# Maxima of two heads in one VectorE instruction, and two score banks in place of three

## The edit

Scores have two banks in place of three. A maximum buffer is two banks wide and there are two of them (four banks in place of three). A unit is now a block for two heads: TensorE writes one head into each half, and one VectorE instruction reduces both. The 44 units computed ahead of the loop become 22.

```diff
--- before.py
+++ after.py
@@ -439,7 +439,8 @@
 
 
 
-    BR, XR, PR = 3, 3, 3
+    BR, XR, PR = 2, 2, 3
+    HP = HG // 2
     STRIPS = [slice(n * HD, (n + 1) * HD) for n in range(P // HD)]
     ROWM = 3 * HD
     PIECES = 6
@@ -457,10 +458,10 @@
 
 
 
-        return [(s, c, t, j, b) for t in range(TC) for j in range(HG) for b in range(c + 1)]
+        return [(s, c, t, h, b) for t in range(TC) for h in range(HP) for b in range(c + 1)]
 
     NMX = 2 * sum(len(units(0, c)) for c in range(NC))
-    AHEAD = 44
+    AHEAD = 22
     BEFORE = (units(0, 0) + units(0, 1))[:AHEAD]
     TODO = [x for s in range(3) for c in range(NC) for x in units(s, c)][AHEAD:AHEAD + NMX]
     PLAN = [[] for _ in ROUND]
@@ -472,7 +473,7 @@
         for n, x in enumerate(todo):
             at = first + n * (end - first) // len(todo)
             PLAN[at].append(x)
-            if x[2:] == (TC - 1, HG - 1, x[1]):
+            if x[2:] == (TC - 1, HP - 1, x[1]):
                 ROWS_AT[at + 1].append(x[:2])
                 assert s == 2 or at + 1 < START[x[:2]]
 
@@ -531,7 +532,7 @@
         down_scale = sb("down_scale", [P, PW], F16)
         down_lo = sb("down_lo", [P, PW], F32R)
         sc_ps = [ctx.enter_context(nc.psum_tensor(f"sc_ps{n}", [P, C], F32)) for n in range(BR)]
-        mx_ps = [ctx.enter_context(nc.psum_tensor(f"mx_ps{n}", [P, C], F32)) for n in range(XR)]
+        mx_ps = [ctx.enter_context(nc.psum_tensor(f"mx_ps{n}", [P, 2, C], F32)) for n in range(XR)]
         y_ps = ctx.enter_context(nc.psum_tensor("y_ps", [P, C], F32))
         sum_ps = ctx.enter_context(nc.psum_tensor("sum_ps", [P, C], F32))
 
@@ -808,12 +809,12 @@
             def maxima(todo, units_before, chunks_before):
 
                 chunks = 0
-                for n, (s, c, t, j, b) in enumerate(todo):
+                for n, (s, c, t, h, b) in enumerate(todo):
                     dve.wait_ge(mx_ready, units_before + n + 1)
-                    nc.vector.reduce_max(max_part[:, t * HG + j, b:b + 1],
-                                         mx_ps[mx_bank[0] % XR][:, 0:bank_width(c, t, b)], X).then_inc(mx_free, 1)
+                    nc.vector.reduce_max(max_part[:, t * HG + 2 * h:t * HG + 2 * h + 2, b],
+                                         mx_ps[mx_bank[0] % XR][:, :, 0:bank_width(c, t, b)], X).then_inc(mx_free, 1)
                     mx_bank[0] += 1
-                    if (t, j, b) == (TC - 1, HG - 1, c):
+                    if (t, h, b) == (TC - 1, HP - 1, c):
 
 
                         dve.wait_ge(mx_free, units_before + n + 1 + MX0 + XR)
@@ -866,18 +867,20 @@
 
             def unit_scores(x, bank, free):
 
-                s, c, t, j, b = x
+                s, c, t, h, b = x
                 w = bank_width(c, t, b)
                 q0 = c * C + t * P
 
                 pe.wait_ge(mx_free, free)
-                for n, strip in enumerate(STRIPS):
-                    last = nc.tensor.matmul(mx_ps[bank][strip, 0:w], q_st[s % 2][0:ROWM, j, q0 + n * HD:q0 + (n + 1) * HD],
-                                            k_st[s % 2][0:ROWM, j, b * C:b * C + w], start=True, stop=(b < c),
-                                            tile_position=(0, n * HD))
-                if b == c:
+                for half in range(2):
+                    j = 2 * h + half
                     for n, strip in enumerate(STRIPS):
-                        last = nc.tensor.matmul(mx_ps[bank][strip, w - P:w], keep["identb"][:, strip],
+                        last = nc.tensor.matmul(mx_ps[bank][strip, half, 0:w],
+                                                q_st[s % 2][0:ROWM, j, q0 + n * HD:q0 + (n + 1) * HD],
+                                                k_st[s % 2][0:ROWM, j, b * C:b * C + w], start=True, stop=(b < c),
+                                                tile_position=(0, n * HD))
+                    for n, strip in enumerate(STRIPS if b == c else []):
+                        last = nc.tensor.matmul(mx_ps[bank][strip, half, w - P:w], keep["identb"][:, strip],
                                                 keep["mask_qk"][:, :], start=False, stop=True, tile_position=(0, n * HD))
                 last.then_inc(mx_ready, 1)
 
```

## The computation

```python
h = layernorm(x) * (1 + ca) + sa
q, k, v = heads(h @ w_qkv + b_qkv)
attn = einsum("bhqd,bhkd->bhqk", q, k) / sqrt(32)
attn = softmax(where(causal, attn, -inf), axis=-1)
y = einsum("bhqk,bhkd->bhqd", attn, v)
x = x + ga * (y @ w_out + b_out)
# then a gated feed-forward layer with 4-bit weights
```

## Where the time went without the edit

| what | us |
|---|---|
| time, median of 3 runs | 1212.56 (1210.74 to 1213.63) |
| profiled execution | 1211.61 |
| span of the profile | 1210.0 |
| TensorE matmul busy | 1051.4 (87%) |
| VectorE busy | 888.4 (73%) |
| ScalarE busy | 559.1 (46%) |
| GpSimd busy | 266.0 (22%) |
| maxima on VectorE, 684 instructions | 386.2 |
| exponentials on ScalarE, 640 instructions | 305.8 |

### Its profile

How to read it: one execution, slowest core, us unless ns; L and a number is a source line. 1 busy time by engine, 2 the same in 40 slices (tenths; PEclk the granted TensorE clock), 3 DMA queues, 4 the chain that set the end, 5 groups by cost and what they waited for, 6 DMA issues and landing times. The chain is left out here.

```text
span 1210.0 us, 32861 instructions
## 1 busy us (share of the span) xinstructions
PE 1051.4 (87%) x12440; PEld 583.2 (48%) x12440; DVE 888.4 (73%) x1520; ACT 559.1 (46%) x1054; POOL 266.0 (22%) x249
## 2 busy tenths in 40 slices
PE   1899995999999999898999999936989898899896
PEld 1777772443444444444434445433555455355453
DVE  6655565899779876599888886537787887877864
ACT  3122210555765667555666667603334434524532
POOL 3000001100232101100033111020522633443344
PEclk9999997799999999899999999968999999999998
DMA  7333247431123501132012521042001201100000
GB/s 261 130 113 113 94 141 170 108 81 46 41 63 99 129 17 35 43 85 76 15 59 77 124 74 35 2 148 105 1 1 35 70 1 35 47 22 0 13 23 35
DMA packets 46100, 83.72 MB, mean 69 GB/s; under 512 B 3586, under 2 KB 23554, under 8 KB 45826
## 3 DMA queue, kind: packets, MB, share of 16 engines
q1 hardware_dynamic: 36452, 50.66, 14.5%
q0 software_dynamic: 5328, 21.11, 5.7%
q10 hardware_dynamic: 4176, 9.97, 2.3%
HBM read 57.86 MB, written 23.86 MB: 68 GB/s over the span
## 5 line engine op out<-in xcount | busy, mean ns | idle before, releaser
L813 DVE TENSOR_REDUCE max_part<-mx_ps 128x1 f32<-128x512 f32 (+3 forms) x684 | 386.2, 599 | 112.5 <-PE mx_ps L875 58.2
L764 ACT ACTIVATE prob<-sc_ps 128x512 f32<-128x512 f32 (+3 forms) x640 | 305.8, 533 | 195.0 <-PE sc_ps L942 111.1
L875 PE MATMUL mx_ps<-k_st,q_st 96*32 96x512 f16 (+3 forms) x2736 | 248.1, 359 | 32.2 <-DVE max_part L813 18.2
L1404 DVE SCALAR_TENSOR_TENSOR gu<-d_ps,sc,gu 128x512 f32<-128x512 f32 x264 | 191.0, 747 | 66.2 <-PE d_ps L1538 62.6
L942 PE MATMUL sc_ps<-q_st,k_st 97*32 97x512 f16 (+3 forms) x2560 | 190.4, 351 | 12.9 <-ACT q_st L741 5.4
L875 PEld LDWEIGHTS mx_ps<-k_st,q_st 96*32 96x32 f16 x2736 | 79.3, 96 | 177.6 <-DVE max_part L813 110.5
L964 PE MATMUL y_ps<-prob,v_g 128*32 128x512 f32 (+3 forms) x1280 | 148.1, 531 | 2.7 <-ACT y L753 2.3
L976 PE MATMUL sum_ps<-prob,ones 128*32 128x512 f32 (+3 forms) x1280 | 146.9, 527 | 1.4 <-issue 1.4
L1253 ACT ACTIVATE gu<-a_ps,sc 128x512 f32<-128x512 f32 x88 | 60.5, 688 | 159.5 <-PE a_ps L1538 133.3
L1537 PE MATMUL d_ps<-h_hi_c,w_gu 128*128 128x512 f16 x264 | 102.6, 389 | 22.4 <-DVE gu L1404 21.5
L942 PEld LDWEIGHTS sc_ps<-q_st,k_st 97*32 97x32 f16 x2560 | 71.9, 97 | 73.8 <-ACT prob L764 25.3
(11 more groups left out here) (150 smaller groups left out, 1500.5 us busy)
## 6 DMA issues: line engine op xcount, KB each, us to landing
packed<-in_packed POOLq DMA_DIRECT2D x24, 352.0 KB, 3.5
qk_parts<-qs SPq DMA_DIRECT2D x32, 256.0 KB, 2.1
mod_w<-in_wmod ACTq DMA_DIRECT2D x6, 1024.0 KB, 6.9
k_st<-qk_parts SPq DMA_DIRECT2D x12, 512.0 KB, 4.9
q_st<-qk_parts SPq DMA_DIRECT2D x12, 512.0 KB, 5.0
v_g<-v_rows SPq DMA_DIRECT2D x5, 1024.0 KB, 5.7
xs<-in_x SPq DMA_DIRECT2D x4, 1024.0 KB, 7.0
v_rows<-vf SPq DMA_DIRECT2D x16, 256.0 KB, 2.1
```

Source lines behind the costliest of these rows:

```text
L764: nc.scalar.activation(prob[:, at % PR, j, lo(c, k):C], sc_ps[entry[0] % BR][:, lo(c, k):C], ACT.Exp).then_inc(prob_ready, 1)
L813: nc.vector.reduce_max(max_part[:, t * HG + j, b:b + 1], mx_ps[mx_bank[0] % XR][:, 0:bank_width(c, t, b)], X).then_inc(mx_free, 1)
L875: last = nc.tensor.matmul(mx_ps[bank][strip, 0:w], q_st[s % 2][0:ROWM, j, q0 + n * HD:q0 + (n + 1) * HD], k_st[s % 2][0:ROWM, j, b * C:b * ...
L1404: nc.vector.scalar_tensor_tensor(out=gu[:, o % 2, s, :], in0=d_ps[n % DB][:, :], scalar=sc_gu[:, s * IT + o, k:k + 1], in1=gu[:, o % 2, s, :],
```

## Measured

Change in run time: +1.3%.

The changed kernel takes 1229.9 us (1227.89 to 1230.16, 4 runs) against 1213.1 us of the kernel before in the same comparison: a ratio of 1.0131, 95% interval 1.011 to 1.0152. It is slower by 16.8 us; faster was forecast. The profiled execution took 1230.16 us, its span is 1228.6 us.

The account below looks back on a forecast made before the run. In the loop TensorE was taken as busiest, VectorE next and level with it in dense stages; before the loop VectorE alone set the pace. 1212.6 - 18 + 13 gave about 1207 us, range 1190 to 1227.

Parts of the forecast that it names:

- a gain of 18 us: Whole kernel: 3.3 us before the loop, 11 us in the dense stages and 4 us of scattered waits.
- a cost of 13: Loss of the third score bank: 0.8 us for each of 16 chunks, 13 us.
- A maximum instruction has 149 ns of its own: VectorE's maxima: 1.04 ns a column plus 149 ns each; 342 fewer instructions save 51 us, most of it off the path.
- Ahead of the loop VectorE alone sets the pace: Maxima computed before the attention loop: 22 fewer instructions at 149 ns each gain 3.3 us.
- The dense stages: First 21 of 80 steps of each round, VectorE and TensorE level: 11 of 17 us gained.
- scattered waits: Waits for maxima outside the dense stages and the opening: 4 us gained.
- The third score bank costs 0.8 us in each of 16 chunks: Scores wait for the exponential two before, one exponential (598 ns) later than now: 13 us in all.
- the places named: Where the later release is uncovered: a chunk's start, where ScalarE copies two banks out, and the four row copies.
- weight-load waits: Weight loads at chunk starts and row copies already wait for exponentials 11.2 us in 200 us, hidden so far.
- The strongest way to the other side: Score writes delayed in most steps, 0.15 us in each of 160, 24 us more: about 1231 us; no separate chance given.
- the later release: With two score banks, a score is written only after the exponential two before it, one exponential (598 ns) later.

## Review

### Why the prediction was wrong

The prediction added up a gain of 18 us and a cost of 13 to 1207 us, faster than before; the changed kernel takes 1229.9 us, slower by 16.8.

**The main cause.** The change takes away the third score bank, and that costs 17 us. With two score banks and nothing else changed the kernel took 1229.8 us in place of 1212.7, which is already the time of the changed kernel (1229.9). The third bank had bridged the row copies: once for each of 16 chunks ScalarE copies four rows of maxima out of a score bank, 2.4 us in a row. With two banks, TensorE's waits for these copies rise from 5.4 to 19.5 us. Given a bank of their own, so that they held none of the two, the kernel took 1221.3 us: half of the loss was the bank they hold. Much of the other half shows as 12.6 us of waits for exponentials (0.9 before), and 11.3 of these 12.6 us end within 0.7 us after a row copy: those exponentials stood behind the copies on ScalarE. On a page of the Trainium skill, Perfetto Trace Analysis, section Identifying Performance Opportunities, the same gap repeating on the engine that should be saturated is called a possible sign that there is too little SBUF or PSUM for the next tile; the trace of the changed kernel agrees, with 16 gaps of up to 1.5 us before scores.

**What the rest of the change did.** Four maximum banks in place of three gave 9.5 us back (1220.3 with two score banks and four single maximum banks). Reading two heads at once took that away again: 7.4 us in the maxima ahead of the loop (the changed kernel with single maxima there took 1222.5), and 2.2 us in the loop, which is near what these runs can resolve. 17.1 - 9.5 + 7.4 + 2.2 = 17.2 us, against the 16.8 that the change cost; since the runs follow one another from the kernel before to the changed one, this sum must come out and is no check of its own.

**What the forecast missed.** It lay about 23 us too low. By the runs, the opening makes up 10.7 of these (a gain of 3.3 forecast, a loss of 7.4 measured), the loop 7.7 (a gain of 15 forecast, 9.5 - 2.2 = 7.3 measured), the third bank 4.1 (13 forecast, 17.1 measured).

The prediction, point by point:

- *A maximum instruction has 149 ns of its own, so 342 fewer save VectorE 51 us.* This step failed where it matters, at an engine that runs without gaps. By its duration a pair is 147 to 148 ns shorter than two singles, as the forecast had it. But back-to-back instructions overlap: wide singles start 598 ns apart, not 684, and wide pairs about 1135, so a pair saves about 60 ns there. The last 28 singles ahead of the loop show it: they read 11264 columns in 13.64 us, which at 1.044 ns a column leaves 67 ns for each instruction. VectorE's busy time for maxima fell by 33 us only (386.2 to 353.2), and its idle time ahead of maxima grew by 49.6 (112.5 to 162.1).
- *Ahead of the loop VectorE alone sets the pace, so 22 instructions fewer gain 3.3 us.* This step failed most, with the wrong sign: the pairs lost 7.4 us there. A row that shows an engine without gaps tells what sets the pace with the buffers that are there. Two pair buffers are coarser than three single ones: VectorE then stood for 0.3 to 0.8 us at nearly every second pair, and the way from the first maximum to the first row copy grew from 20.5 to 25.0 us. TensorE's granted clock also stayed at half from 195 to 235 us, so that the first steps of the loop ran slowly too; but with 44 single maxima there the first exponential came 6.6 us sooner, so nearly all of the loss lies before it.
- *The dense stages and scattered waits give 15 us.* This step was too large by half: 7.3 us came, and from another source. In the loop, with two score banks, pairs came out 2.2 us slower than four single banks. From 225 us on TensorE's waits for maxima were 16.5 us before, 8.9 in the changed kernel, and 6.7 with two score banks and four single maximum banks, where VectorE has all 684 maxima to do. TensorE waited for a bank more than for VectorE's rate, and a bank more is what helped. With three score banks kept (by laying the sums into the products' bank) pairs and four maximum banks together brought 8.5 us, 1205.0 against 1213.5, still little over half of the forecast, and no run tells the pairs' part of it.
- *The third score bank costs 0.8 us in each of 16 chunks, 13 us.* The mechanism was right and the size was low: 17.1 us, 1.07 us a chunk. Of the places named, the row copies are the main one: with two score banks alone 11.9 of the 18.3 us lost over the loop fall into the steps around them. The 0.8 us was set beside weight-load waits that three banks still hid, and no row showed what two would leave open.
- *The strongest way to the other side: scores meet the later release in most steps, and the time is about 1231 us.* The time came near this by coincidence, and by another way: matmuls waited for exponentials 1.3 us before scores, and 4.9 us before the row maxima were laid down. The loss sits at the row copies, most of which fall inside a chunk, and in the opening.

### What to carry to other kernels

Count a buffer by the longest hold that it bridges, not by the usual one: in most steps two score banks were enough, and the third was paid for by one 2.4 us stretch of copies for each chunk. Before instructions are merged to relieve an engine, see whether its producer waits for its rate or for a free buffer; here one more single buffer gave 9.5 us, and the merged instruction, which must wait for two halves and frees them together, gave that back. Price an instruction by the distance from start to start in a stretch without gaps; its duration in the trace promised 149 ns here where about 60 were to be had. Time saved on an engine that runs without gaps is gained only as far as the coarser buffers still let the next work arrive.

### What was not expected of the hardware

- The copy of a single row of 512 elements on ScalarE takes 575 ns, nearly the 597 ns of the exponential of 128 rows of 512. Four rows on four partitions cost as much as four full banks.
- One VectorE instruction that reads 2 x 512 columns out of two PSUM banks takes 1220 ns. The line through the singles, 149 ns and 1.044 ns a column, gives 149 + 1024 x 1.044 = 1218 ns: passing from one bank to the next shows no cost.
- Accumulating the sums into the products' bank left the time as it was (ratio 1.0005). It mixes the two, so the output is not the layer's: the run shows what sharing a bank costs in time, and not a layout that could be used.
